# Pool's last setup step moved behind a block boundary, the experts' bias transfers moved to the sync engine

### What does this kernel compute?

```python
x = x + conv_ref(_ln_c(x), temperature, qkv_w, qkv_b, proj_w, proj_b)   # 8 heads, q and k l2-normalised
t = _to_tokens(x)
# ffn: probs = softmax(t_n @ gate_w + gate_b); top 2 of 4 experts, weights renormalised
#   h = gelu(t_n @ w1[e] + b1[e]); y = h @ w2[e] + b2[e]; out = sum of the two, weighted
t = t + ffn_ref(_ln_t(t), gate_w, gate_b, w1, b1, w2, b2)
x = _from_tokens(t, x)
```

### What was edited?

Pool's conversion of the token numbers and the two writes of stand-in rows into `y_tokens`, which ended its setup program, now stand at the head of its program in the pass block. The writes read `rows[:, i * NT // 2, 0:C]` in place of `rows[:, 0, 0:C]`. VectorE waits for the conversion (`s_fill` at 5) before it first uses the numbers. The 28 transfers of the experts' biases are issued by the sync engine at the head of its pass program, not by the scalar engine at the end of its setup program.

```diff
@@ setup block, scalar
                                ACT.Copy).then_inc(s_ones, 1)
-            mlp.pack_biases(act.dma_start, b1, b2)
@@ setup block, gpsimd
                               allow_small_or_imprecise_dtypes=True))
-            pool.wait_ge(s_filled, 16 * NPAIR)
-            fill.now(pool.tensor_copy(rows_id, iota_i[:, :]))
-
-            for i in range(2):
-                spare = B * NTOK + i * P
-                pool.dma_start(mlp.y_tokens[spare:spare + P, :], rows[:, 0, 0:C]).then_inc(s_scatter[i], 8 * NT)
@@ row_pairs
+        if number == 1:
+            dve.wait_ge(s_fill, 5)
         route.mark(dve.tensor_tensor(pick[:, :, 0:1], gates[:, :, 2:3], unmask[:, :, 1:2], ALU.mult))
@@ pass block, sync
+            mlp.pack_biases(sp.dma_start, mlp_args[3], mlp_args[5])
             sp_image(sp, -1, 1)
@@ pass block, gpsimd
+
+            pool.wait_ge(s_filled, 16 * NPAIR)
+            pool.tensor_copy(rows_id, iota_i[:, :]).then_inc(s_fill, 1)
+            pool.wait_ge(s_fill, 5)
+
+            for i in range(2):
+                spare = B * NTOK + i * P
+                pool.dma_start(mlp.y_tokens[spare:spare + P, :], rows[:, i * NT // 2, 0:C]).then_inc(s_scatter[i], 8 * NT)
             pool_image(pool, -1, 1)
```

### What does the profiler show before the change?

How to read it: one execution, slowest core, us unless ns; L and a number is a source line. 1 busy time by engine, 2 the same in 40 slices (tenths; PEclk the granted TensorE clock), 3 DMA queues, 4 the chain that set the end, 5 groups by cost and what they waited for, 6 DMA issues and landing times. The chain is left out here.

```text
span 2557.4 us, 57736 instructions
## 1 busy us (share of the span) xinstructions
PE 2368.7 (93%) x20228; PEld 1451.7 (57%) x20228; DVE 1681.7 (66%) x4966; ACT 1889.6 (74%) x2967; POOL 1424.5 (56%) x1511
## 2 busy tenths in 40 slices
PE   3799999999999999999999975899999999999997
PEld 2334334334334433433433322799999999999887
DVE  4657678767867867876786765555656565566553
ACT  3487887788788788778778853677777777777775
POOL 3334446535535544643553523577777777777775
PEclk9799999999999999999999988899999999999999
DMA  4221222222112112222211343788788887888775
GB/s 80 62 51 39 50 62 51 51 51 62 49 44 61 51 46 67 51 51 51 59 49 33 78 130 102 293 295 299 292 323 321 313 306 291 323 319 311 288 296 201
DMA packets 174131, 380.64 MB, mean 149 GB/s; under 512 B 23220, under 2 KB 140676, under 8 KB 156180
## 3 DMA queue, kind: packets, MB, share of 16 engines
q1 hardware_dynamic: 155876, 349.55, 41.4%
q0 software_dynamic: 12912, 26.99, 3.0%
q10 hardware_dynamic: 5056, 0.42, 0.3%
HBM read 279.41 MB, written 47.48 MB: 128 GB/s over the span
## 5 line engine op out<-in xcount | busy, mean ns | idle before, releaser
L825 ACT ACTIVATE probs<-ps_s 128x1024 f32<-128x1024 f32 x1024 | 1008.3, 1023 | 210.1 <-PE ps_s L718 206.9
L1458 POOL TENSOR_TENSOR h_split<-h_f,h_split 128x256 f16<-128x256 f32 x828 | 562.6, 692 | 217.8 <-ACT h_f L1431 214.6
L1377 PE MATMUL ps_h<-m_xn_t,packs 128*128 128x256 f16 x4140 | 588.0, 273 | 4.7 <-DMA packs<-expert_pack 3.0
L1427 ACT ACTIVATE h_split<-ps_h,packs 128x256 f16<-128x256 f32 x828 | 392.9, 475 | 240.7 <-PE ps_h L1377 240.1
L731 PE MATMUL ps_o<-probs,v_aug 128*32 128x512 f32 x4096 | 547.0, 606 | 1.1 <-DVE o_sb L851 0.7
L1391 PE MATMUL ps_y<-packs,h_split 128*128 128x192 f16 x4968 | 544.9, 246 | 2.1 <-POOL h_split L1458 2.1
L1103 POOL TENSOR_TENSOR inv_norm<-sumsq,minus_half 128x16 f32<-128x16 f32 x128 | 380.5, 2972 | 273.9 <-DVE sumsq L1046 273.6
L1391 PEld LDWEIGHTS ps_y<-packs,h_split 128*128 128x128 f16 x4968 | 434.9, 97 | 21.6 <-POOL h_split L1458 3.0
L1377 PEld LDWEIGHTS ps_h<-m_xn_t,packs 128*128 128x128 f16 x4140 | 389.7, 98 | 36.4 <-issue 5.3
L1431 ACT ACTIVATE h_f<-ps_h,packs 128x256 f32<-128x256 f32 x828 | 386.7, 467 | 0.0
L718 PE MATMUL ps_s<-even 98*128 98x512 f16 x1024 | 300.2, 383 | 12.8 <-ACT probs L825 11.0
(11 more groups left out here) (224 smaller groups left out, 2802.4 us busy)
## 6 DMA issues: line engine op xcount, KB each, us to landing
packs<-expert_pack SPq DMA_DIRECT2D x138, 1635.0 KB, 8.7
even<-heads SPq DMA_DIRECT2D x192, 96.0 KB, 2.4
stacks_odd<-heads SPq DMA_DIRECT2D x192, 96.0 KB, 2.4
tile_rows<-sorted_rows SPq DMA_DIRECT2D x69, 200.0 KB
tokens<-in_x_dram SPq DMA_DIRECT2D x16, 768.0 KB, 5.5
y_in<-y_tokens SPq DMA_DIRECT2D x15, 768.0 KB, 4.4
out_dram<-y_out SPq DMA_DIRECT2D x15, 768.0 KB, 11.4
even<-heads SPq DMA_DIRECT2D x128, 48.0 KB
```

The source lines that it names most:

```text
L825: act.activation(probs[:, u % PRING, :], ps_s[:, u % 2, :, :].rearrange("p f n -> p (f n)"), ACT.Exp).then_inc(s_probs, 1)
L1377: mm = pe.matmul(ps_h[:, (STEPS * tile + n) % HBUF, 0:TROWS], w1(par, slot, w, k), xn_t[0:rows_k, par, c, :], start=(i == 0), stop=(i == 4))
L1427: act.activation(h_split[:, (STEPS * tile + n) % HSPLIT, 0, :], ps_h[:, (STEPS * tile + n) % HBUF, 0:TROWS], ACT.Gelu, bias=bias1(par, slo ...
L1458: pool.tensor_tensor(h_split[:, (STEPS * tile + n) % HSPLIT, 1, :], h_f32[:, (STEPS * tile + n) % HBUF, :], h_split[:, (STEPS * tile + n) ...
```

### How fast was the old version?

| | before |
|---|---|
| median of 3 runs | 2556.93 us (2554.29 to 2562.77) |
| profiled execution, its own time | 2559.17 us |
| its span | 2557.4 us |
| TensorE busy | 2368.7 us, 93% of the span |
| ScalarE busy | 1889.6 us, 74% |
| VectorE busy | 1681.7 us, 66% |
| Pool busy | 1424.5 us, 56% |
| setup, 0 to 25 us: TensorE, VectorE, ScalarE, Pool busy | 9.01, 10.90, 15.22, 7.50 us |
| 25 to 33 us: the same | 0, 0, 0, 1.52 us |
| 33 to 52 us: the same | 9.76, 11.40, 1.47, 4.20 us |
| granted clock of TensorE in 0 to 33, 66 to 72, 110 to 256 us | 1.00, 0.50, 1.00 |

### Did it help?

Run time stayed within half a per cent, down by 0.15%.

Over 20 runs of each kernel, the kernel before took 2559.05 us and the changed one 2554.55 us (medians, 4.5 us apart). The ratio is 0.9985, with a 95% interval from 0.9978 to 0.9992, so the kernel became 0.15% faster, 3.8 us by the ratio. The profiled execution of the changed kernel took 2554.47 us, its span is 2552.7 us (2557.4 before).

A forecast was written before the change was run, and what follows sets the result against it. Attention passes and expert stage fill nearly all of the span, unchanged; only the setup's end moves, from Pool at 29.73 us to the Vector engine at 24.87 us. 2556.9 - 4.9 = 2552 us, range 2545 to 2560 us.

The forecast's parts named there:

- within 0.3% of the time before: Whole kernel: the case of a time within 0.3% of before, given a chance of 0.78.
- The start of the passes: Boundary from setup block to pass block: the setup would end with the Vector engine, its last memset at 24.87 us.
- Pool's tail: End of setup: Pool waits until 27.85 us for the fill, copies, and issues two transfers until 29.73 us.
- The crossing: From the setup's last work to TensorE's first matmul of the pass: 3.3 us before, said to remain.
- The sum of the start: Block boundary: setup ends at 24.87 us instead of 29.73 us, so the passes start 4.9 us earlier.
- The lead to the end: From first image to kernel end: the whole 4.9 us comes off 2556.9 us, giving 2552 us, 0.19% less.
- a place in the setup that they leave: Scalar queue in the setup: its bias issues, which ran to about 25 us, leave.
- The added work: Pass block: 28 sync-engine bias issues take about 18 us, 28 to 46 us; Pool done at about 29.7 us; off the path.
- the second image's load: Sync queue behind the bias issues: slips from 37.81 us to 46 us, its tokens wanted only at about 97 us.
- The way to a slower time: Sync queue: bias issues take twice as long, heads' copies come late, TensorE's clock stays lowered; about 2566 us; slower by over 0.3%: 0.07.

### Why the prediction held, and where it missed

The forecast was 2552 us, 4.9 us less and within 0.3% of the time before. Measured were 2554.55 us against 2559.05 us, a ratio of 0.9985 (0.9978 to 0.9992), that is 3.8 to 4.5 us less. Where the gain starts was forecast rightly; that its size came close is luck, as the steps below show.

**The start of the passes.** The prediction took the setup to end with the Vector engine once Pool's tail was gone. The trace shows that: the first matmul of the passes follows the Vector engine's last memset. This is the main cause of the faster time: the passes begin 7.42 us earlier (33.03 to 25.61 us), because the setup no longer ends with Pool's wait for the fill of the sorted rows and its two transfers.

**The crossing, mis-sized.** The prediction let 3.3 us remain between the last work of the setup and the first matmul of the passes, and so put the earlier start at 4.9 us. Behind the Vector engine this crossing took 0.54 us. With only the two transfers moved, and Pool's conversion still the last thing in the setup, it took 0.53 us. So the 3.3 us came with Pool's two transfers at the end of the block. The sum of the start was 2.5 us too small.

**The lead to the end, mis-stated.** The prediction carried the earlier start whole to the end. Call lead the time by which an instruction of the changed kernel comes earlier than the same one before. It was 7.44 us at the first scores of the attention. TensorE came to them on its slow clock (granted 0.50), and in the profiles it stayed there for 11.5 us instead of about 6, which took 2.3 us; with the transfers moved alone the same stretch took about 0.1 us of a 6.5 us lead, so this share varies from kernel to kernel. Then Pool paused ahead of a transfer, after 14,464 rows sent in the pass block. The 256 rows at the head of that block moved the pause onto a transfer that the Vector engine awaits: over the stretch around it 2.3 us of lead went, 1.8 us of them in this longer wait. At the next load 2.4 us were left, and at the start of the expert stage 0.6 us. The profiled execution of the changed kernel ends 4.7 us early all the same; the other 4 us appear in the expert stage, which the change doesn't touch, and what made them isn't shown. So the measured 3.8 to 4.5 us are not accounted for step by step. The 4.9 us forecast are close to them by luck: a start taken too small met losses left out, and the end of the path is open.

**The two parts.** The prediction gave the bias transfers only a place in the setup that they leave. They did more: with the biases moved alone, a fill of the sorted rows took 2.7 us from issue to landing instead of 7.1 us, Pool's wait ended at 20.64 us instead of 27.85 us, the first matmul came at 25.39 us, and the kernel took 2552.67 us against 2558.3 us (ratio 0.9976, 0.9967 to 0.9984). Pool's part alone also brought an early start (26.13 us), but only 0.9991 (0.9982 to 1.0000). So either part alone frees the boundary, and the second one on top makes the start no earlier; in the traces Pool's part is the one that brings the loss in the last image's pass.

**The added work.** That it stays off the path was right: 28 issues of the sync engine took 17.95 us, ended 13 us ahead of the first copy of heads, and the second image's load at 43.56 us instead of 37.81 us held nobody up. Pool was done with the moved work at 27.5 us, not at 29.7 us as forecast, as the fill had landed by the time that it asked. The way to a slower time, late copies of heads, did not occur.

**What stays open.** What Pool does in its pause isn't seen in any trace. The Trainium skill (DMA: Bandwidth & Descriptors, section "SWDGE vs HWDGE vs iDMA") says that GpSimd writes the descriptors of its transfers into rings that the DMA engines drain. A pause after a fixed number of rows would fit a ring that is used up, but no run here shows the ring. Of seven variants of the change, the changed kernel among them, four had the pause ahead of the awaited transfer and lost 2.0 to 2.7 us of lead there (ratios 0.9985 to 0.9996), three had it elsewhere and lost none (0.9974 to 0.9977). Between the two groups lie 0.08 to 0.22% (2 to 5.6 us), in part more than the stretch accounts for. Three of the four lost some 2 us more before the expert stage, at a granted clock of 0.63 to 0.77 between 1544 and 1548 us where the kernel before had 1.00, and why it fell there wasn't tested. The fourth, with the first stand-in transfer in two halves, kept its clock and 3.0 us of lead there, and yet its ratio was 0.9993. No kernel was run in which the changed order is kept and the pause put elsewhere, so that the pause costs time at the end is argued from the two groups and not shown alone. Why the crossing took 3.3 us is open too: with the biases moved alone, and Pool's two transfers still in the setup, the first matmul came 1.8 us after their last issue.

### What carries over to other kernels?

Before pricing the end of a block, ask which engine ends it and with what. Here it was Pool, with a wait for fills that landed late beside many small transfers (7.1 us instead of 2.7 us) and with two transfers of its own, and the first matmul came 8.2 us after the Vector engine had ended its part. When two edits lift the same wait, run each alone: here the one that only took small transfers out of the way was enough, and the other brought a loss 1,480 us later. A time won at the start must be followed to the end, at the same loads or stores in both traces, before it is counted.

### What did the runs show of the hardware?

In the kernel before, the setup ended with the issue of two transfers by Pool, and the first matmul of the next block came 3.3 us after it. With the two transfers behind the boundary it came 0.53 us after Pool's last instruction. The 3.3 us are no fixed price: with the two transfers in the setup and the biases out of it, it came 1.8 us after Pool's last issue.

The biases go out as 28 transfers, 24 of them of only 0.5 KB. In the three kernels that issue them in the setup, fills of 200 KB took 6.6 to 7.1 us to land (median of six); in the five that issue them later, 2.7 us.

Pool paused once in the passes, for 1.2 to 3.2 us, and once in the expert stage, for 2.7 us, each time ahead of the transfer that follows 14,464 rows sent in that block, in all eight kernels. Neither six more instructions nor the same rows in three transfers instead of two moved the pause in the passes, while 128 rows at the head moved it by one transfer of 128 rows and 256 rows by two. Rows of 768 and of 800 bytes gave the same count.
